# A graph attention kernel: row indices copied by ScalarE, and no gathers for the padding

## The edit

ScalarE instead of GpSimd copies the 16 indices of each tile row into `ix`: those of chunks 0 and 1 at the start of a layer, and from then on, in the turn of chunk c, those of chunk c + 2. GpSimd waits for the copy as before. The four gathers of the last quarter of each layer's last chunk, which hold padding alone, are left out; TensorE's wait for that quarter counts the gathers that are left, so it does not wait for new rows there.

```diff
--- before.py
+++ after.py
@@ -668,29 +668,21 @@
 
             @block.gpsimd
             def _(pool):
-                def index(ch):
-                    was = ch.before(3)
-                    if was:
-                        pool.wait_ge(s["keys_t"], was.quarters(NQ - 1))
-                    pool.tensor_copy(ix[ch.tri][:, :], edge_ix[:, bass.ds(ch.c, 1), 0:CT].rearrange("p a k -> p (a k)")).then_inc(s["indexed"], 1)
-
                 def body(ch, prev, older, nxt):
                     if ch is None:
                         return
                     was = ch.before(3)
-                    if not ch.before(1):
-                        index(ch)
                     pool.wait_ge(s["indexed"], ch.all + 1)
                     pool.nop(nofuse=True)
                     for q in range(NQ):
+                        if isinstance(ch.turn, int) and ch.c == NCH - 1 and q == NQ - 1:
+                            continue
                         if was:
                             pool.wait_ge(s["messages"], was.quarters(q))
                             pool.nop(nofuse=True)
                         for j in range(q * QT, (q + 1) * QT):
                             pool.indirect_dma_start(kv[ch.tri][:, j, :], None, table[:, :],
                                                     bass.IndirectOffsetOnAxis(ap=ix[ch.tri][:, j:j + 1], axis=0)).then_inc(s["rows_in"][ch.tri][q], 16)
-                        if nxt and q == 1:
-                            index(nxt)
 
                 over_chunks(pool, l, body)
 
@@ -723,6 +715,12 @@
                         act.wait_ge(s["q_spread"], ch.quarters(q) - 2)
                     a.activation(spread[q % 2][:, :, :].rearrange("p k e -> p (k e)"), dist_s[q % 2][:, :], ACT.Relu, bias=1.0, scale=-1.0).then_inc(s["spread_made"], 1)
 
+                def index(ch):
+                    was = ch.before(3)
+                    if was:
+                        act.wait_ge(s["keys_t"], was.quarters(NQ - 1))
+                    a.activation(ix[ch.tri][:, :], edge_ix[:, bass.ds(ch.c, 1), 0:CT].rearrange("p a k -> p (a k)"), ACT.Copy).then_inc(s["indexed"], 1)
+
                 def query_out(ch, q, first):
                     act.wait_ge(s["q_spread"], ch.quarters(q))
                     if not first:
@@ -734,6 +732,8 @@
                 def body(ch, prev, older, nxt):
                     first = ch is not None and not ch.before(1)
                     if first:
+                        index(ch)
+                        index(nxt)
                         build_spread(ch, 0, True)
                         build_spread(ch, 1, True)
                         query_out(ch, 0, True)
@@ -756,6 +756,8 @@
                     if nxt:
                         build_spread(nxt, 0, False)
                         build_spread(nxt, 1, False)
+                    if nxt and not (isinstance(nxt.turn, int) and nxt.c == NCH - 1):
+                        index(Chunk(l, nxt.turn, nxt.k + 1))
                     if prev:
                         build(prev, 1)
                     if nxt:
@@ -782,7 +784,9 @@
                     last.then_inc(s["q_spread"], 1)
 
                 def turn_keys(ch, q, first):
-                    pe.wait_ge(s["rows_in"][ch.tri][q], (ch.use3 + 1) * (16 * QT))
+                    last = isinstance(ch.turn, int) and ch.c == NCH - 1 and q == NQ - 1
+                    missing = (l + last) if ch.tri == (NCH - 1) % 3 and q == NQ - 1 else 0
+                    pe.wait_ge(s["rows_in"][ch.tri][q], (ch.use3 + 1 - missing) * (16 * QT))
                     if not first:
                         pe.wait_ge(s["products"], ch.quarters(q) - 2)
                     for k in range(QT):
```

## The computation

```python
def hgt_layer(x, ntype, src, dst, etype, Wk, Wq, Wv, Wa, pri, Watt, Wmsg, skip):
    k = typed_linear(x, ntype, Wk).reshape(n, H, HD)
    q = typed_linear(x, ntype, Wq).reshape(n, H, HD)
    v = typed_linear(x, ntype, Wv).reshape(n, H, HD)
    k_e, q_e, v_e = (k[src], q[dst], v[src])
    ...
    # kw, mv: k_e and v_e times the matrix of the edge's type (of 6)
    a = jnp.sum(kw * q_e, axis=-1) * pri.T[etype] / SQRT_D
    amax = jax.ops.segment_max(a, dst, num_segments=n)
    ea = jnp.exp(a - amax[dst])
    esum = jax.ops.segment_sum(ea, dst, num_segments=n)
    attn = ea / esum[dst]
    msg = (mv * attn[:, :, None]).reshape(-1, H * HD)
    h = jax.ops.segment_sum(msg, dst, num_segments=n)
    h = typed_linear(h, ntype, Wa)
    alpha = jax.nn.sigmoid(skip)[ntype][:, None]
    return h * alpha + x * (1.0 - alpha)
# twice, then layernorm(x + result)
```

## Baseline

| | |
|---|---|
| time, median of 3 runs | 4691.02 us (4690.84 to 4695.14) |
| the profiled execution | 4688.69 us, span 4686.9 us |
| TensorE matmul busy | 3766.9 us (80%) |
| VectorE busy | 3471.1 us (74%) |
| GpSimd busy | 3401.6 us (73%) |
| ScalarE busy | 3153.4 us (67%) |
| mean granted clock of TensorE | 0.917 |

### Profiler output for the unedited kernel

The page is one execution under the profiler, slowest core; times in us unless marked ns, Lnnn a source line. Parts: engine busy times, 40 slices in busy tenths (PEclk is TensorE's granted clock), DMA queues, the critical chain, the costliest instruction groups (busy, mean ns, idle before and its releaser), DMA issues. The chain is left out here.

```text
span 4686.9 us, 126508 instructions
## 1 busy us (share of the span) xinstructions
PE 3766.9 (80%) x28361; PEld 3408.0 (73%) x28361; DVE 3471.1 (74%) x12158; ACT 3153.4 (67%) x7273; POOL 3401.6 (73%) x3546
## 2 busy tenths in 40 slices
PE   4968878887877888778798887888887878788887
PEld 3867777777777777777676777777777777777777
DVE  3547777787777777777864777777777777777787
ACT  2456777777777777777533777777777777777774
POOL 3667777777777777777466777777777777777773
PEclk7989999999999999999898998999999999989988
DMA  6666666666666666666357666666666666666662
GB/s 178 264 208 190 198 197 196 194 191 195 196 194 190 194 196 198 197 193 191 103 191 255 182 196 194 194 190 194 197 194 193 190 193 195 193 188 195 196 196 68
DMA packets 743822, 897.53 MB, mean 191 GB/s; under 512 B 125226, under 2 KB 597918, under 8 KB 742814
## 3 DMA queue, kind: packets, MB, share of 16 engines
q1 hardware_dynamic: 586014, 464.57, 32.2%
q0 software_dynamic: 155136, 423.83, 31.9%
q10 hardware_dynamic: 1792, 0.10, 0.0%
HBM read 795.86 MB, written 92.18 MB: 189 GB/s over the span
## 5 line engine op out<-in xcount | busy, mean ns | idle before, releaser
L690 POOL DMA_INDIRECT edge_kv<-kv_table,edge_ix x3232 | 3074.5, 951 | 958.4 <-issue 886.9
L810 PE MATMUL bank<-edge_onehot,edge_msg 128*128 128x128 f32 x6464 | 956.7, 302 | 191.5 <-DVE edge_msg L885 190.7
L894 DVE TENSOR_TENSOR acc<-acc,bank 128x128 f32 x3232 | 919.1, 284 | 202.8 <-PE bank L815 61.4
L710 ACT ACTIVATE edge_dist<-ramp,edge_ix 128x128 bf16<-128x128 f32 x3232 | 1020.8, 388 | 0.0
L810 PEld LDWEIGHTS bank<-edge_onehot,edge_msg 128*128 128x128 f32 x6464 | 858.3, 211 | 220.5 <-issue 112.2
L781 PE MATMUL bank<-edge_spread,edge_qw 128*128 128x128 f32 x6464 | 922.0, 288 | 24.1 <-DMA edge_qw<-queries 22.7
L730 ACT ACTIVATE edge_qe<-bank 128x512 f32<-128x512 f32 x808 | 476.1, 589 | 663.0 <-PE bank L781 643.3
L797 PE MATMUL bank<-edge_prod,head_sum 128*128 128x128 f32 x6464 | 912.6, 292 | 0.3
L781 PEld LDWEIGHTS bank<-edge_spread,edge_qw 128*128 128x128 f32 x6464 | 834.0, 202 | 42.8 <-ACT edge_spread L724 23.6
L797 PEld LDWEIGHTS bank<-edge_prod,head_sum 128*128 128x128 f32 x6464 | 817.3, 202 | 18.1 <-DVE edge_prod L878 0.7
L789 PE MATMUL bank<-ident,edge_kv 128*128 128x128 f32 x3232 | 527.7, 288 | 269.0 <-DMA edge_kv<-kv_table,edge_ix 267.0
(11 more groups left out here) (141 smaller groups left out, 3647.7 us busy)
## 6 DMA issues: line engine op xcount, KB each, us to landing
edge_qw<-queries SPq DMA_DIRECT2D x3232, 64.0 KB
edge_pl<-places SPq DMA_DIRECT2D x202, 512.0 KB
kv_table<-tab_rows SPq DMA_DIRECT2D x100, 768.0 KB, 3.5
edge_kv<-kv_table,edge_ix POOLq DMA_INDIRECT x3232
edge_em<-edge_masks SPq DMA_DIRECT2D x202, 192.5 KB
queries<-tab_q_rows SPq DMA_DIRECT2D x50, 128.0 KB, 3.2
edge_tm<-tile_masks SPq DMA_DIRECT2D x202, 4.0 KB
ntype_i<-in_node_type SPq DMA_DIRECT2D x1, 3125.0 KB, 11.5
```

What stands on the lines that cost most here:

```text
L690: pool.indirect_dma_start(kv[ch.tri][:, j, :], None, table[:, :], bass.IndirectOffsetOnAxis(ap=ix[ch.tri][:, j:j + 1], axis=0)).then_inc(s ...
L710: last = a.activation(dist[q % 2][:, k, :], ramp[:, :], ACT.Abs, bias=rel[:, j:j + 1], scale=-1.0)
L810: last = t_.matmul(ag_ps[q % 2][:, k * TE:(k + 1) * TE], msg[:, q * QT + k, :], onehot[ch.par][:, q * QT + k, :], start=True, stop=True)
L894: v.tensor_tensor(acc[:, bass.ds(at[j], TE)], acc[:, bass.ds(at[j], TE)], ag_ps[q % 2][:, k * TE:(k + 1) * TE], ALU.add).then_inc(s["added ...
```

## Timing with the edit

New time over old: 0.9963, so close to no change.

| | before | after |
|---|---|---|
| median | 4690.84 us (7 runs, 4687.84 to 4695.14) | 4671.99 us (7 runs, 4669.25 to 4681.35) |
| profiled execution, span | 4686.9 us | 4677.7 us |

The ratio is 0.9963, 95% interval 0.9952 to 0.9975: the change takes 18.9 us off, by the interval 11.7 to 22.5 us. The forecast was 4667 us. The profiled execution of after, 4679.42 us, is one of the longer of the seven.

The account below looks back on a forecast made before the run. GpSimd's own instruction stream was taken to set the pace of the edge stage. Gaps 16.8 us, longer gathers 4 us and padding 3 us made 24 us off 4691, so 4667 us, range 4659 to 4678 us.

Parts of the forecast that it names:

- The main cause: Edge stage: GpSimd, nearly always waiting for its own instruction stream, sets the pace; taking 202 copies off it gains time.
- The price of a copy at its own place: GpSimd's edge-stage stream: 43.0 us of copies and 34.4 us of gaps replace 60.6 us of ordinary gaps; gain 16.8 us.
- The padding gathers: End of each layer's last chunk: leaving out eight gathers saves only the waits for last rows, 3 us in all.
- The copy on ScalarE: ScalarE gains 202 copies of about 0.2 us, about 11 us before GpSimd needs them; idle time there, so no cost.
- The stated way to a slower kernel: ScalarE's copy delays query copies; VectorE, TensorE and ScalarE set the period: 40 us more, 4728 us; slower given 0.03.
- 4 us for the longer gather behind a copy: GpSimd's edge stage: the gather behind a copy takes 0.96 or 0.97 us, delaying the next 0.01 to 0.03 us.

## Review

### Why the prediction was right in direction and a little too large

**The main cause holds.** The kernel became 18.9 us faster (4690.84 to 4671.99 us, ratio 0.9963, interval 0.9952 to 0.9975), mainly because a copy of 0.21 us left GpSimd 202 times. GpSimd issues one gather every 1.25 us, 0.95 us of work and a gap of 0.30 us, and this stream sets the pace of the edge stage. With the copy moved alone, and the padding still gathered, the kernel took 4675.99 us against 4693.05 us, 17 us less. With the change in place and a copy of the same shape put back on GpSimd, into a tile that nobody reads, it took 4689.07 us against the same 4693.05 us, and nearly all the gain was gone.

**The price of a copy at its own place was right within 2 us.** The prediction did not take the 213 ns of a copy as its price. It took what the copy and the gap behind it add to a gap that is there anyway: 16.8 us in all. Around the copy the traces of before and after show 0.073 us more in one spacing and 0.021 us more in the next, 19 us in all for 202 copies where 21 were forecast; some 15 us of this are gaps and 4 us the longer gather behind a copy (0.970 us where others at that place take 0.949 us).

**The padding gathers give a quarter of their time or a little more.** Leaving out eight gathers frees 10 us of GpSimd. The prediction counted only the waits for their rows at the end of each layer, 1.6 us a layer, 3 us in all. The traces of before and after show 1.1 and 1.3 us, 2.4 us in all, and those of three other kernels without these gathers 3.6 to 4.1 us in all. Left out alone, they moved the median by 4.5 us with an interval (0.9983 to 1.0001) that holds 3 us and not 10.

**The copy on ScalarE costs nothing that shows.** The prediction said so from ScalarE's idle time and from where the copy stands, some 11 us before GpSimd needs it (11.5 us in the median, by the trace of after). With four more operations of 0.2 us behind each copy the kernel took 4675.96 us, within the spread of the changed kernel (4669.25 to 4681.35 us), and ScalarE's wait for TensorE shrank from 635.1 to 523.8 us, about by the 102.2 us of work that was added. The stated way to a slower kernel, a copy that delays the query copies on the chain, fails on this. (Its 4728 us is 4691 less the 3 us of the padding and 40 us more.)

**The term that was mis-sized: 4 us for the longer gather behind a copy.** The sum was 24 us: 16.8 in the gaps, 4 in the gathers, 3 for the padding. The median moved by 18.9 us, and 24 lies just outside the interval of 11.7 to 22.5 us. Six traces, three with a copy on GpSimd and three without, show where it went; everything in us, for 3224 gathers (in the two kernels that gather the padding, eight ordinary gathers and gaps are taken off), the last column above 0.30 us for each wait:

| kernel | gathers, busy | gaps between them | waits for messages |
|---|---|---|---|
| before | 3067.0 | 997.1 | 1.1 |
| padding left out alone | 3066.0 | 999.7 | 3.2 |
| the change, with a spare copy on GpSimd | 3067.1 | 1001.3 | 4.6 |
| the change | 3063.8 | 985.1 | 4.0 |
| copy moved alone | 3069.9 | 984.5 | 2.9 |
| the change, with four more operations on ScalarE | 3067.0 | 983.0 | 1.9 |

The gaps fell by 15.2 us in the mean, near the 16.8 forecast. The gathers did not get shorter: 3066.7 us in the mean with the copy and 3066.9 us without. The gathers behind a copy did lose their 4 us, but others grew: 138 to 166 of them took over 1.0 us without the copy, 109 to 117 with it. So 15.2 us, nothing, and 2.4 to 4.1 us for the padding make 17.6 to 19.3 us, where 18.9 us were measured. With one trace of each kernel, and 3063.8 to 3069.9 us among the three without the copy, this says that the term was not seen, not that it is exactly zero.

Between before and after alone the account looks different: GpSimd's stream (first gather to last, the gathers left out allowed for) should have become 21 us shorter by the prediction and became 15.1 us shorter, and half of the difference is a rise of the waits for messages by 2.9 us, mainly one wait of 3.3 us behind a pause of VectorE of 7.47 us. By the other four traces this looks like chance of these two executions. The waits are as long with the copy on GpSimd as without it (3.0 and 2.9 us in the mean), so they do not explain the shortfall.

**Where the pauses of VectorE do count.** VectorE pauses 30 times in each kernel, as often as its two loops of 16 turns go back to their start, 146 us in all by the trace of before; GpSimd is mostly slow enough that it does not notice. It did where one gather of 16 was left out in every chunk from the fourth on (so part of the rows were old ones): of 245 us freed only 190 us were gained, and GpSimd waited 60 us beyond its ordinary gaps for messages. With two left out, 341 of 490 us were gained and 135 us were such waits.

The Trainium skill, "Runtime: NRT & Kernel Launch", section "Instruction fetch mechanics", says that a taken branch to a page that is not at hand forces a fetch before execution goes on. That would fit the pauses of 3.5 to 7.5 us once per turn, which the trace labels "issue"; no run here tried a loop without them, so this stays an explanation and is not shown. GpSimd, whose loop goes back as often, has no longer gap labelled "issue" than 0.3 us between its gathers, before and after.

**What stays open.** Why other gathers take longer when the copy is gone was not tested. The long ones are not spread evenly: in the trace of after 170 of the 3224 gathers ran beside VectorE's `edge_ends` operation behind its second scan, and they took 976 ns in the mean, the others 949 ns; before it was 975 and 950 ns. Which neighbour or traffic lengthens them is not known. The 8.2 us by which the rest of the program was longer in the profiled execution of after are of that execution: the second table stage took 179.0 us in it, and 173.4 to 174.2 us in the five other kernels of the table, which do the same there.

### What to carry to other kernels

When an engine's stream of short, evenly spaced instructions sets the pace, price a small operation on it by the change of the gaps around it, not by its duration: here 0.21 us of copy cost some 0.075 us of gap, because it filled part of a gap. Moving it to an engine with idle time was worth that; work left out at the very end of the stream was worth only the last waits behind it, 2.4 to 4.1 us of 10. Do not count on small differences in the length of other instructions: look at their sum in several kernels, with and without the change, before one of them enters the forecast. A long wait found in one trace explains a shortfall only if the traces without the change lack it.

### What the runs showed of the hardware that I had not expected

VectorE stands still for 3.5 to 7.5 us (146 us in 30 pauses before, 140 us after) each time its loop over six chunks starts over, with no semaphore to explain it. The summary line of the wait list of the kernel before:
```profile
DVE edge_fwd L931 <- issue: 146.4, 30, 6.7
```
In a loop of 121 us a turn this is 4% of VectorE's time, and it cost next to nothing here: GpSimd's waits for messages above its ordinary gaps were 1.1 us in all before and 4.0 us after. ScalarE's small operations of 0.20 us follow each other at less than their length: four of them took 0.52 us in all, as the timeline of the kernel with four more operations shows:
```profile
1023.67 0.20 ACT L723 ACTIVATE edge_ix<-edge_ix 128x16 int32 x1
1023.78 0.52 ACT L764 ACTIVATE edge_spare<-ramp 128x16 bf16<-128x16 f32 x4
```
